# A transformer layer in float32 halves: where mask comparisons, score steps and GpSimd's work stand in their queues

## The edit

In the masks of the last block, the comparisons of the first pair of inner tiles are done over the whole width after the gating product of `r = 2`, and the two parts compare only the second pair. The gating product (1, 0) moves ahead of the last operation of block 0's mask. In the list of steps, the opening has another order (`split` 4, `v_turn`, `max` 6, `project` 5 and others move), one score step more goes ahead of `value` 12, and the `o_split` of group 2 moves from step 12 to step 14. The first pass of an interleaved `max` is issued ahead of the waits of its `scores` step. GpSimd gets new waits: before weight pieces of blocks 2 and 3 (`masked`, `hs_lo_done`), before the split of projection 4 (`max_split_done`), and before the scaling of group 2 (`probs_added`).

```diff
@@ -398,11 +399,11 @@
                        ("turn", 2), ("norm", 3), ("project", 0), ("rotate", 0), ("turn", 3), ("load_exp", 0),
                        ("project", 1), ("split", 0), ("rotate", 1), ("project", 2), ("split", 1), ("rotate", 2),
                        ("project", 3), ("split", 2), ("rotate", 3), ("project", 4), ("split", 3),
-                       ("max", 0), ("rotate", 4), ("max", 1), ("v", 0), ("max", 2), ("max", 3), ("v_turn", 0),
-                       ("max_split", 0), ("max", 4), ("max_turn", 0),
-                       ("max", 5), ("scores", 0), ("subtract", 0), ("split", 4), ("max", 6),
-                       ("scores", 1), ("subtract", 1), ("max", 7), ("scores", 2), ("subtract", 2), ("max_split", 1),
-                       ("max", 8), ("scores", 3), ("subtract", 3), ("max_turn", 1), ("project", 5), ("max", 9),
+                       ("max", 0), ("rotate", 4), ("max", 1), ("v", 0), ("max", 2), ("max", 3), ("split", 4), ("max_split", 0), ("max", 4),
+                       ("v_turn", 0), ("max_turn", 0),
+                       ("max", 5), ("max", 6), ("scores", 0), ("subtract", 0), ("max", 7),
+                       ("scores", 1), ("subtract", 1), ("max_split", 1), ("max", 8), ("scores", 2), ("subtract", 2),
+                       ("max_turn", 1), ("max", 9), ("scores", 3), ("subtract", 3), ("project", 5),
                        ("scores", 4), ("rotate", 5), ("subtract", 4))
 
         LAST_STEPS = (("out", 0), ("add_out", 0), ("out", 1), ("add_out", 1), ("out_early", 2), ("out", 2),
@@ -456,12 +457,14 @@
                     add_scores()
                     if splits:
                         found.append(("max_turn", g + 2))
+                    if j == ADDED_FROM:
+                        add_scores()
                     found.append(("value", j))
                     add_scores()
                     found.append(("sum", j))
                     if kt == TILES - 1 and g < CHUNKS - 1:
                         found.append(("normalise", g))
-                if kt == 0 and g > 0:
+                if kt == (2 if g == CHUNKS - 1 else 0) and g > 0:
                     found.append(("o_split", g - 1))
                 if j == 0:
                     found.append(("split", 5))
@@ -594,6 +597,11 @@
             def ffn(f):
                 for u in range(BLOCKS):
                     for r in range(R):
+                        if u >= 2 and r == 0:
+
+                            pool.wait_ge(masked, part_index(f, u, 0) * R)
+                        if u == 2 and r == 1:
+                            pool.wait_ge(hs_lo_done, low_tiles_before(f, u, 0))
                         for n in SPLITS[f].get((u, r), ()):
                             low_piece(n)
                 for part in range(parts(LAST)):
@@ -630,6 +638,9 @@
                 if step == "rotate" and index not in SUMMED_BY_DVE:
                     rotate_rest(pool, index, rotate_step_pool, steps_of_pool(index), rotated_by_pool)
                 if step == "split" and index not in SUMMED_BY_DVE:
+                    if index == EARLY:
+
+                        pool.wait_ge(max_split_done, 1)
                     split_low(pool, index, split_by_pool)
                 if step == "value" and index == 0:
                     pool.wait_ge(projected_v, 1)
@@ -637,6 +648,9 @@
                     pool.memset(k_stack[STACKED:STACKED + ROWS_STACKED, :, :].bitcast(FP32), 1.0).then_inc(ones_stacked, 1)
                     pool.wait_ge(ones_stacked, 1)
                 if step == "normalise" and index < CHUNKS - 1:
+                    if index == CHUNKS - 2:
+
+                        pool.wait_ge(probs_added, 2 * (ADDED - 1))
                     scale_outputs(pool, index)
                 if step == "o_split" and index < CHUNKS - 1:
                     split_outputs(pool, index)
@@ -787,17 +801,28 @@
                 for at in stored_parts(t) if f == 1 else (slice(0, H),):
                     dve.scalar_tensor_tensor(x[:, t, at], y[:, t, at], 0.5, x[:, t, at], ALU.mult, ALU.add).then_inc(x_added, 1)
 
+            def compare_first_pair(f):
+
+                dve.wait_ge(mag_done, 2 * (f * (BLOCKS + 1) + LAST) + parts(LAST))
+                dve.tensor_tensor(first[:, 0, :], mag[:, 0, :], mag[:, 1, :], ALU.is_ge).then_inc(first_pair_step, 1)
+                dve.tensor_tensor(top[:, 0, :], mag[:, 0, :], mag[:, 1, :], ALU.max).then_inc(first_pair_step, 1)
+                dve.wait_ge(first_pair_step, 3 * f + 2)
+                dve.tensor_tensor(mag[:, 0, :], mag[:, 0, :], mag[:, 1, :], ALU.min).then_inc(first_pair_step, 1)
+
             def compare(f, u, part):
 
 
                 at = part_columns(u, part)
-                even, odd = mag[:, 0:R:2, at], mag[:, 1:R:2, at]
+                pairs = slice(1, 2) if u == LAST else slice(0, 2)
+                even, odd = mag[:, 2 * pairs.start:R:2, at], mag[:, 2 * pairs.start + 1:R:2, at]
                 before = MASK_STEPS * part_index(f, u, part)
                 dve.wait_ge(mag_done, 2 * (f * (BLOCKS + 1) + u) + (3 + part if parts(u) == 2 else 2))
-                dve.tensor_tensor(first[:, :, at], even, odd, ALU.is_ge).then_inc(mask_step, 1)
-                dve.tensor_tensor(top[:, :, at], even, odd, ALU.max).then_inc(mask_step, 1)
+                dve.tensor_tensor(first[:, pairs, at], even, odd, ALU.is_ge).then_inc(mask_step, 1)
+                dve.tensor_tensor(top[:, pairs, at], even, odd, ALU.max).then_inc(mask_step, 1)
                 dve.wait_ge(mask_step, before + 2)
                 dve.tensor_tensor(even, even, odd, ALU.min).then_inc(mask_step, 1)
+                if u == LAST:
+                    dve.wait_ge(first_pair_step, 3 * f + 3)
                 dve.wait_ge(mask_step, before + 3)
                 dve.tensor_tensor(both[:, 0, at], mag[:, 0, at], top[:, 1, at], ALU.is_ge).then_inc(mask_step, 1)
                 dve.tensor_tensor(both[:, 1, at], mag[:, 2, at], top[:, 0, at], ALU.is_gt).then_inc(mask_step, 1)
@@ -814,6 +839,9 @@
                 dve.tensor_tensor(keep[:, 0:R:2, at], first[:, :, at], split[:, :, at], ALU.mult).then_inc(mask_step, 1)
                 dve.wait_ge(mask_step, before + 8)
                 dve.tensor_tensor(keep[:, 1:R:2, at], split[:, :, at], keep[:, 0:R:2, at], ALU.subtract).then_inc(mask_step, 1)
+                if (u, part) == (0, 0):
+
+                    gated(f, 1, 0)
                 dve.wait_ge(mask_step, before + 9)
                 pairs = keep[:, :, at].rearrange("p (a e) n -> p a e n", e=2)
                 dve.tensor_tensor(pairs, pairs, both[:, :, at].unsqueeze(2).broadcast_to((P, 2, 2, width)),
@@ -845,11 +873,10 @@
                             gated(f, u, r)
                         if r == 1 and u > 0:
                             masked_low(f, u - 1, 0)
+                        if (u, r) == (LAST, 2):
+                            compare_first_pair(f)
                     compare(f, u, 0)
                     choose(f, u, 0)
-                    if u == 0:
-
-                        gated(f, 1, 0)
                     apply(f, u, 0)
                 compare(f, LAST, 1)
                 masked_low(f, LAST, 0)
@@ -1140,12 +1167,12 @@
                     beside = BESIDE.get(index)
                     if beside is not None:
                         wait_max(beside)
+                    if beside is not None:
+                        max_products(beside, 0)
                     wait_rows(pe, g, pair)
                     wait_split(pe, EARLY - 1 + g)
                     if index == 0:
                         pe.wait_ge(constants_set, 5)
-                    if beside is not None:
-                        max_products(beside, 0)
                     wait_pair_free(pe, pair_of(step, index))
                     for n in range(len(PASSES)):
                         if beside is not None and n + 1 < len(PASSES):
```

More of the change, by code:

```diff
@@ L185, in macaron_layer @@
         mask_step = sem("mask_step")
+        first_pair_step = sem("first_pair_step")
         masked = sem("masked")
```

## The program it belongs to

```python
def ffn(x):                                  # w_gate, w_up: 512 x 2048, w_down: 2048 x 512
    h = silu(x @ w_gate) * (x @ w_up)
    g = h.reshape(B, S, I // 4, 4)           # of each group of 4 the two of largest magnitude stay
    _, idx = top_k(abs(g), 2)
    pos = arange(4)
    mask = (pos == idx[..., 0:1]) | (pos == idx[..., 1:2])
    return (g * mask).reshape(B, S, I) @ w_down

def attention(x):                            # 16 heads of 32, 4 key/value heads
    Q, K, V = heads(x @ W_q), heads(x @ W_k), heads(x @ W_v)
    Qr, Kr = rope(Q), rope(tile(K, 4))
    p = softmax(Qr @ Kr.T / sqrt(32))
    return merge(p @ tile(V, 4)) @ W_o

x = x + 0.5 * ffn(layernorm(x))
x = x + attention(layernorm(x))
x = x + 0.5 * ffn(layernorm(x))
```

## Baseline

| | |
|---|---|
| time before, median of 3 runs | 406.85 us (406.38 to 407.77) |
| the profiled execution's own time | 405.99 us |
| its span on the core shown (core 4) | 404.2 us; all cores 402.9 to 404.2 us |
| mean granted TensorE clock, by core | 0.992 to 1.000 |
| busy: TensorE (PE) | 387.5 us, 96% |
| busy: VectorE (DVE) | 228.0 us, 56% |
| busy: GpSimd (POOL) | 183.0 us, 45% |
| busy: ScalarE (ACT) | 169.3 us, 42% |
| chain that ended last | PE 74%, DVE 16%, ACT 5%, DMA 2%, issue 2%, POOL 1% |

### One profiled run, no edit

The page is one execution under the profiler, slowest core; times in us unless marked ns, Lnnn a source line. Parts: engine busy times, 40 slices in busy tenths (PEclk is TensorE's granted clock), DMA queues, the critical chain, the costliest instruction groups (busy, mean ns, idle before and its releaser), DMA issues.

```text
span 404.2 us, 5426 instructions; the slowest of 8 cores (402.9 to 404.2 us)
## 1 busy us (share of the span) xinstructions
PE 387.5 (96%) x2118; PEld 290.1 (72%) x2118; DVE 228.0 (56%) x335; ACT 169.3 (42%) x228; POOL 183.0 (45%) x143
## 2 busy tenths in 40 slices
PE   7899999999999989899999998999999999999996
PEld 6688788888888868574434432789878888888884
DVE  4711955935634987757565716651194683653493
ACT  1744173272164144254356576344527327114211
POOL 3558069175065363517284243224907827404032
PEclk9999999999999999989999999999999999999999
DMA  8846117246034000110114130000621613100002
GB/s 220 256 158 204 54 52 202 59 122 191 2 104 157 0 0 2 42 38 0 54 66 119 54 102 5 0 0 17 218 79 55 204 54 137 72 2 0 2 0 104
DMA packets 10553, 32.41 MB, mean 80 GB/s; under 512 B 1432, under 2 KB 1816, under 8 KB 10528
## 3 DMA queue, kind: packets, MB, share of 16 engines
q1 hardware_dynamic: 10528, 32.07, 25.4%
HBM read 29.43 MB, written 1.05 MB: 75 GB/s over the span
## 4 chain that ended last, share of the span: by engine, by line
PE 74%; DVE 16%; ACT 5%; DMA 2%; issue 2%; POOL 1%; SPq 1%; DVEq 0%; POOLq 0%
PE banks L988 37%; PE banks L996 14%; PE banks L1050 5%; PE banks L1112 4%; PE banks L1192 3%; PE banks L1175 3%; DMA stage<-weights 2%; PE banks L1064 2%; PE banks L1059 2%; DVE first L797 2%; DVE top L798 1%; DVE neg_max L898 1%; DVE mag L800 1%; DVE keep L819 1%; DVE h L826 1%
## 5 line engine op out<-in xcount | busy, mean ns | idle before, releaser
L576 POOL TENSOR_TENSOR w<-stage,w 128x1024 fp32r<-128x1024 f32 x26 | 64.8, 2518 | 47.6 <-ACT w L650 47.6
L988 PE MATMUL banks<-xt_hi,w 128*128 128x512 f32 (+1 forms) x304 | 83.6, 358 | 2.5 <-POOL w L576 1.5
L988 PE MATMUL banks<-xt_hi,wb 128*128 128x512 f32 x256 | 80.0, 390 | 0.9 <-DVE h L839 0.9
L839 DVE TENSOR_TENSOR h<-h,banks 128x512 f32<-128x512 f32 x32 | 21.9, 686 | 97.5 <-ACT h L683 97.5
L683 ACT ACTIVATE h<-banks 128x512 f32<-128x512 f32 x32 | 19.1, 597 | 118.1 <-PE banks L988 118.1
L988 PEld LDWEIGHTS banks<-xt_hi,w 128*128 128x128 f32 x304 | 54.3, 189 | 12.1 <-DVE xt_lo L781 3.4
L988 PEld LDWEIGHTS banks<-xt_hi,wb 128*128 128x128 f32 x256 | 48.1, 188 | 11.7 <-DVE h L839 1.7
L988 PE MATMUL banks<-xt_lo,w 128*128 128x512 f32 (+1 forms) x152 | 54.0, 355 | 0.0
L898 DVE TENSOR_REDUCE neg_max<-banks 128x2 f32<-128x1024 f32 x32 | 38.8, 1219 | 22.3 <-PE banks L1050 22.3
L988 PE MATMUL banks<-xt_lo,wb 128*128 128x512 f32 x128 | 49.8, 389 | 0.0
L576 POOL TENSOR_TENSOR odd<-stage,odd 128x1024 fp32r<-128x1024 f32 x8 | 21.4, 2700 | 58.9 <-ACT odd L650 58.9
(11 more groups left out here) (122 smaller groups left out, 535.4 us busy)
## 6 DMA issues: line engine op xcount, KB each, us to landing
stage<-weights SPq DMA_DIRECT2D x53, 512.0 KB, 4.2
wb<-wb SPq DMA_DIRECT2D x24, 64.0 KB, 2.0
residual<-tokens SPq DMA_DIRECT2D x4, 256.0 KB, 3.5
out<-residual SPq DMA_DIRECT2D x3, 256.0 KB, 2.1
cos<-cosines SPq DMA_DIRECT2D x1, 256.0 KB, 9.1
sin<-sines SPq DMA_DIRECT2D x1, 256.0 KB, 9.9
out<-residual SPq DMA_DIRECT2D x2, 128.0 KB, 1.8
ident<-identity SPq DMA_DIRECT2D x1, 64.0 KB, 4.9
```

The source lines that it names most:

```text
L576: pool.tensor_tensor(piece_home(n, 1), stage[:, n % SLOTS, :], piece_home(n, 0).bitcast(FP32), ALU.subtract).then_inc(w_lo_by_pool, 1)
L839: dve.tensor_tensor(h[u % 2][:, r, :], h[u % 2][:, r, :], gu[:, r % 2, 1, :], ALU.mult).then_inc(h_done, 1)
L988: last = nc.tensor.matmul(gu[:, r % 2, kind, at], w[a][:, k, r, :], xt[b][:, k, at], start=k == 0 and n == 0, stop=k == KC - 1 and n == 2)
```

## Measured

Faster: a run takes 0.98% less time than it did.

The changed kernel takes 402.48 us (median of 10 runs, 401.68 to 405.68) against 406.78 us before in the same sessions; the ratio is 0.9902, with a 95% interval of 0.9879 to 0.9925. The profiled execution took 402.50 us, its span on the core shown (core 2) is 400.7 us, and the spans of the cores are 398.7 to 400.7 us. One of the ten runs before (442.86 us) and one of four with the old opening put back (429.27 us) fell into a slower state of the chip, and the ratios leave them out.

What follows compares the result with a forecast made beforehand. TensorE was taken to bound the kernel, busy for 387.5 of 404.2 us. Masks 1.8, opening 1.2 and last group 1.2 us sum to 4.2 us off 406.85, giving 402.6 us, range 400.6 to 404.8.

Steps and rivals of the forecast that it cites:

- the masks: Feed-forward passes: earlier gating product of block 1 and earlier first-pair comparisons together save 1.8 us of TensorE's waits.
- GpSimd's new waits: GpSimd's waits on masks should already be met when its weight pieces arrive; no time of their own counted.
- Block 1's early gating product: Both feed-forward passes: issued one wide mask operation earlier, it removes all of TensorE's 0.9 us wait.
- The last block's comparisons: First pair compared during the last gating product: low-halves chain about 0.7 us shorter per pass, against a 0.65 us wait.
- The opening: Start of the attention: maximum 5 runs in TensorE's 0.94 us gap; with a little of the clock, 1.2 us saved.
- a little of the clock: Attention opening, granted clock 0.66 over 5 us: partly won back, counted with the gap in the 1.2 us.
- The last group: End of attention: back-to-back exponentials and no addition stretched by GpSimd's scaling save 1.2 of 1.78 us of TensorE's waits.
- The way to slower: Late group 2 scaling delays output projection some 3 us, opening gains nothing, only masks gain: 408.1 us; chance of slower 0.05.

## Review

### Why the prediction's time held and two of its steps did not

The main cause of the measured outcome is the new order of the masks together with GpSimd's new waits in the feed-forward passes. Between TensorE's own records, these passes take 3.0 us less, of 4.0 us less in all; the whole time fell by 4.3 us. Neither does it alone. The kernel before with the masks' new order alone took 413.18 us, 6.8 us more than before; with those two waits alone 407.14 us, the same as before (ratio 1.0005, 0.9984 to 1.0027); with both 404.44 us (ratio 0.9937, 0.9911 to 0.9963), and 3.05 us less in the passes. The second cause is the last group of the attention, 1.6 us, and the new opening gives back 0.6 us.

The forecast of 402.6 us, with 400.6 to 404.8, met 402.48 us by luck, as errors of its terms cancelled: it counted 1.8 us for the masks, which gave 3.0, and 1.2 us for the last group, which gave 1.6, but 1.2 us less for the opening, which took 0.6 us more. For the masks it named waits of 2.2 us in all (0.9 and twice 0.65) and counted 1.8 of them without a reason.

- **GpSimd's new waits were said to be met already when its weight pieces arrive. This step failed, and it is the one that decides the case.** After the change GpSimd's split of the first weight piece for block 2 waits for block 1's masks in both passes: in the first, ScalarE's high piece, from which it subtracts, is ready about 1.6 us before the split begins (76.7 against 78.33 us on core 4). With all four new waits taken out, the changed kernel took 413.54 us. Without them the split begins inside the four mask multiplications, which then take 6.86 us on core 4 instead of 2.50 (6.88 with the masks' order alone), TensorE waits 2.7 us in each pass, and on five of the eight cores in the first pass the granted clock falls behind that wait. In the kernel before, split and multiplications missed each other by a little; speeding TensorE up by 0.75 us was enough to make them meet. A prediction from the trace of before had to move the split along with TensorE, which releases it through ScalarE, and did not. The Trainium skill's page "SBUF — State Buffer", section "SBUF: two separate sides", says that VectorE and GpSimd share a pair of ports as an exclusive lock for a whole instruction, held by a VectorE operation with two SBUF inputs against a GpSimd operation that reads SBUF. The trace agrees: one multiplication takes 0.68 us alone and up to 2.89 us beside a split that takes 2.4 us by itself.
- **Block 1's early gating product: 0.9 us forecast, 1.5 us measured (0.74 and 0.75 us less in the gates).** The mechanism is right, the term too small: one such wait is 0.44 us long, but from start to start two products around it stood 0.83 and 0.34 us apart instead of 0.23, which is 0.71 us.
- **The last block's comparisons: 0.65 us forecast in each pass, 0.36 us measured in the first and 1.17 in the second.** The term is the length of TensorE's wait for the low halves, and in the second pass this wait of 0.6 us vanished with 0.5 us of wider steps between the products around it. In the first, the pair's comparison runs into GpSimd's split of weight piece 26; its `max` takes 2.88 us and pushes the last gating product back. With that split held until the pair is compared, the first pass's tail took 21.76 us as well, and the kernel 402.14 us.
- **The opening: 1.2 us less forecast, 0.6 us more measured. This step failed.** Maximum 5 was to run in TensorE's gap of 0.94 us ahead of the row maxima, and a little of the clock was to come back. That gap is gone, but maximum 5 now runs by itself for 0.96 us, and scores 4 for 0.97 us, where before a maximum and a score step shared their time, pass by pass. On cores at the full clock the opening is 17.6 us after the change, against 16.41 on the one such core before; TensorE is busy there for 14.58 us instead of 13.46, and idle for 3.0 us in both kernels. So the loss is work of TensorE's, and other waits stand in place of the gap. Two of 0.42 and 0.57 us are for VectorE's reductions of 1.22 us each. The wait for the first split of the maxima is 1.6 us instead of 0.7, but no loss of its own: that turn starts 3.8 us after the V projection in both kernels, when VectorE has the split ready. Which of the moved steps costs how much is read from the trace and was not run by itself. At equal clock the new order thus costs 1.2 us; the 0.6 us compares it with cores that mostly lost their clock. The low clock is rarer after the change, on two of eight cores from 160 to 180 us instead of seven, but that the order spares it is not shown: with the old opening and only the masks' order changed, one core of eight lost it, and the seven others had openings of 16.38 to 16.42 us. With the old opening put back the changed kernel took 401.34 us (ratio 0.9876, 0.9860 to 0.9893; the whole change 0.9902, 0.9879 to 0.9925). The intervals overlap, but the opening is 0.55 us shorter and the groups behind it 0.58 us, and every one of the eight cores has groups of 67.41 to 67.48 us against 67.97 to 68.04.
- **The last group: 1.2 us forecast, 1.6 us measured.** ScalarE's exponentials were to run back to back and GpSimd's scaling was to stretch no addition, and so it came: the exponentials run in unbroken pairs, and two additions take 2.36 us. The wait on the scaling carries part of it: without GpSimd's four waits the groups, from the first value product to the first output product, took 69.09 us, with them 68.01, before 69.62.
- **The way to slower, by which GpSimd's late scaling would hold up the output projection, did not come about.** The scaling starts at 248.46 us, after the last addition; its split ends 0.1 us before ScalarE's next copy, which waits for it, but the stretch from the first output product to the next gate product is 13.50 us in both kernels.

### What to carry to other kernels

When two engines can slow each other, a change that speeds up a third moves their work against each other: trace what each of the two is released by, shift both, and see whether they now meet. A wait that orders the off-path engine behind the critical operations costs nothing where that engine has slack (alone it changed nothing here) and can be worth more than the change it protects: 11 us here. Read a gain from the stretch between TensorE's own records, core by core, and compare cores at the same granted clock: where the clock did not fall, a stretch repeats to a few hundredths of a microsecond from core to core (the groups, 67.97 to 68.04 us), where it fell on some cores it does not (the opening before, 16.41 to 17.74 us), and the whole time moves by microseconds from run to run.

### What the runs showed of the hardware

In these traces a VectorE operation with both inputs in SBUF is held up by most of the length of a GpSimd operation, however short it is itself: the 128x512 multiplication from 0.68 to 2.89 us by splits of about 2.4 us, a 128x8 subtraction from 0.17 to 1.13 us by one of 1.27 us. The gating product, whose second input lies in PSUM, is not. In the changed kernel (timeline of core 2) it takes 0.69 us in the middle of two splits, while the four subtractions after it, with both inputs in SBUF, take 3.61 us where the kernel before had 2.60 us:

```profile
80.02 4.77 POOL L579 TENSOR_TENSOR w<-stage,w 128x1024 fp32r<-128x1024 f32 x2 [9.52 <-DVE h L854]
...
82.94 0.69 DVE L867 TENSOR_TENSOR h<-h,banks 128x512 f32<-128x512 f32 x1 [2.40 <-ACT h L697]
83.55 3.61 DVE L862 TENSOR_TENSOR odd<-h,odd 128x512 fp32r<-128x512 f32 x4
```

A short wait of TensorE costs more than its row says: 0.44 us of waiting for the gating product cost 0.75 us of the stretch, and a wait of 2.7 us was followed, on core 4 of the kernel with the masks' order alone, by 3.7 us at a mean granted clock of 0.54, nearly all of it at the lower of its two levels, 1.2 instead of 2.4 GHz. In the second pass of that kernel all gate products together took 113.84 to 113.92 us on the five cores that kept the full clock, and 115.31 to 115.47 us on the three that did not.
